# Angles ahead of the weights' low parts, early query transposes, squares and rotations in single operations

## The diff under test

The angle steps follow the index directly, ahead of the low parts of the key and value weights and of the tokens, and the cosines and sines follow two of the weights' high parts. The squares of the first query tile and of the third key tile are one ScalarE operation each, summed by a VectorE reduction; the other tiles keep one operation per head. A second scale table has its second half negated, so that a rotation is a single addition with the halves of one operand swapped. Queries of the first tile are transposed before the third key tile is projected, their high part is taken earlier, and two filler matmuls ahead of the scores are gone.

```diff
@@ GpSimd
-                if t >= 2:
-                    pool.wait_ge(kr_ready, 2 * (t - 1))
+                if t >= 2:
+                    pool.wait_ge(kr_ready, t - 1)
...
-            query_factor(0, 1)
-
...
+            sines(0)
             sines(1)
             key_sines(0)
-            sines(0)
+            query_factor(0, 1)
             key_factor(0, 2)
             key_sines(1)
             key_factor(1, 3)
+            mask_of(0)
             key_factor(2, 4)
-            mask_of(0)
             query_product(qm1, "C", 1, qm1_pool)
...
-            nc.gpsimd.tensor_tensor(o[:, :, 0, :], a[:, :, 0, :], b[:, :, 1, :], ALU.subtract).then_inc(qr_pool, 1)
-            nc.gpsimd.tensor_tensor(o[:, :, 1, :], a[:, :, 1, :], b[:, :, 0, :], ALU.add).then_inc(qr_pool, 1)
+            nc.gpsimd.tensor_tensor(o, a, b[:, :, ::-1, :], ALU.add).then_inc(qr_pool, 1)
@@ ScalarE
+            def query_squares(t):
+                act.wait_ge(q_out, t + 1)
+                nc.scalar.activation(sq[:], qrow[t][:], ACT.Square).then_inc(q_squares, 1)
+
+            def key_squares(t):
+                act.wait_ge(row_out, t + 1)
+                act.wait_ge(k_sums, G * (t - 1))
+                nc.scalar.activation(sqk[t % 2][:], kvrow[:, t, 0:NKV], ACT.Square).then_inc(k_squares, 1)
...
-            for k in range(KD - 1):
-                kv_weights_high(k)
...
+            for k in range(KD // 2):
+                kv_weights_high(k)
+            trigonometry()
+            kv_weights_high(KD // 2)
             token_high(0)
             kv_weights_high(KD - 1)
             queries_out(0)
-            query_sums(0, range(H // 2))
+            query_squares(0)
             token_high(1)
-            query_sums(0, range(H // 2, H))
+
+            nc.scalar.activation(warm[:, 1:2], half_pi[:], ACT.Exp)
             raw_rows(0)
             token_high(2)
-            act.wait_ge(angles, 1)
-            nc.scalar.activation(trig[:, 0], dist[:], ACT.Sin, bias=half_pi[:], scale=-1.0).then_inc(trig_ready, 1)
-            nc.scalar.activation(trig[:, 1], ang[:], ACT.Sin).then_inc(trig_ready, 1)
-
-            nc.scalar.activation(warm[:, 1:2], half_pi[:], ACT.Exp)
             key_sums(0)
             raw_rows(1)
             token_high(3)
+            query_high(0)
             key_sums(1)
+            positions_before()
+            queries_out(1)
...
             raw_rows(2)
-            key_sums(2)
-            positions_before()
-            query_high(0)
-            queries_out(1)
+            key_squares(2)
             for t in range(KQ):
                 key_high(t)
@@ VectorE
             dve.wait_ge(cst_in, 16)
-            weights_low(0)
+            nc.vector.tensor_scalar(sc_qk[:, 0, :], cst[:, C_QS:C_QS + HD], 1.0, SCALE, ALU.add, ALU.mult).then_inc(qk_scales, 1)
...
+            nc.vector.tensor_copy(sc_turned[:, :, 0:HALF], sc_qk[:, :, 0:HALF]).then_inc(qk_scales, 1)
+            nc.vector.tensor_scalar(sc_turned[:, :, HALF:HD], sc_qk[:, :, HALF:HD], -1.0, None, ALU.mult).then_inc(qk_scales, 1)
...
             nc.vector.scalar_tensor_tensor(out=dist[:], in0=ang[:], scalar=-1.0, in1=ang[:], op0=ALU.mult, op1=ALU.max).then_inc(angles, 1)
+            for k in range(KD - 1):
+                weights_low(k)
+            token_low(0)
+            weights_low(KD - 1)
...
-                nc.vector.tensor_tensor(o[:, :, 0, :], a[:, :, 0, :], b[:, :, 1, :], ALU.subtract).then_inc(done, 1)
-                nc.vector.tensor_tensor(o[:, :, 1, :], a[:, :, 1, :], b[:, :, 0, :], ALU.add).then_inc(done, 1)
+                nc.vector.tensor_tensor(o, a, b[:, :, ::-1, :], ALU.add).then_inc(done, 1)
...
-            token_low(2)
-            cosines(1)
-            key_cosines(0)
+            def query_sums(t):
+                dve.wait_ge(q_squares, 1)
+                nc.vector.tensor_reduce(ms[:, KT + t, :], sq[:].rearrange("p (h d) -> p h d", h=H), AX.X, ALU.add).then_inc(q_sums, 1)
+
+            def key_sums(t):
+                dve.wait_ge(k_squares, 1)
+                nc.vector.tensor_reduce(ms[:, t, 0:G], sqk[t % 2][:].rearrange("p (g d) -> p g d", g=G), AX.X, ALU.add).then_inc(k_reduced, 1)
+
             cosines(0)
             query_product(qm1, "C", cos_ready, qm1_ready)
+            query_product(qm2, "S", sin_ready, qm2_ready)
+            cosines(1)
+            token_low(1)
+            rotate_queries()
+            query_sums(0)
+            token_low(2)
+            key_cosines(0)
             rotate_keys(0)
-            query_product(qm2, "S", sin_ready, qm2_ready)
             key_cosines(1)
-            rotate_queries()
             token_low(3)
             scale_keys(0)
             rotate_keys(1)
             keep_old_keys(0)
+            query_low(0)
+            turn_scales(0)
+            scale_keys(1)
+            keep_old_keys(1)
             key_cosines(2)
             key_sines(2)
-            scale_keys(1)
+            key_sums(2)
             rotate_keys(2)
-            keep_old_keys(1)
             scale_keys(2)
-            query_low(0)
-            turn_scales(0)
@@ TensorE
             project_rows(1)
             transpose_tokens(3)
+            transpose_queries(0)
             project_rows(2)
-            transpose_queries(0)
+            transpose_keys(0)
             project_rows(3, range(2))
-            transpose_keys(0)
             project_rows(3, range(2, 3))
             transpose_keys(1)
             pe.wait_ge(k_sums, G * 2)
             pe.wait_ge(row_out, 2)
             transpose_keys(2)
             project_rows(3, range(3, KD))
-            keep_busy(pt_bank[1], 2)
-
```

More of the change, by code:

```diff
@@ L174, in build @@
         rope = {n: sp_(f"rope_{n}", [P, NA, HD]) for n in "CS"}
-        sc_qk = sp_("sc_qk", [P, 2, HD])
+        sc_qk, sc_turned = sp_("sc_qk", [P, 2, HD]), sp_("sc_turned", [P, 2, HD])
         ms, ms2 = [sp_(n, [P, KT + TT, H]) for n in ("ms", "ms2")]
@@ L218, in build @@
         q_ready, kv_ready, xgT_ready, xgh, xgl = [sem(n) for n in ("q_ready", "kv_ready", "xgT_ready", "xgh", "xgl")]
+        q_squares, k_squares, k_reduced = sem("q_squares"), sem("k_squares"), sem("k_reduced")
         q_out, q_sums, q_rstd, qm1_ready, qm1_pool, qm2_ready, qr_ready, qr_pool = [
@@ L274, in table @@
             return (halves(rope["CS"[e]][:, rows, :]), trig[:, e, rows, :].unsqueeze(2).to_broadcast(shape),
-                    halves(sc_qk[:, kind:kind + 1, :]).to_broadcast(shape))
+                    halves((sc_qk, sc_turned)[e][:, kind:kind + 1, :]).to_broadcast(shape))
         def half_of(w, half):
@@ L368, in key_sines @@
                 pool.wait_ge(row_out, t + 1)
-                pool.wait_ge(sin_ready, 1)
+                pool.wait_ge(sin_ready, 2)
                 if t >= 2:
-                    pool.wait_ge(kr_ready, 2 * (t - 1))
+                    pool.wait_ge(kr_ready, t - 1)
                 nc.gpsimd.tensor_tensor(km2[t % 2][:].rearrange("p (g d) -> p g d", g=G), kvrow[:, t, 0:NKV].rearrange("p (g d) -> p g d", g=G),
@@ L375, in key_factor @@
             def key_factor(t, step):
-                pool.wait_ge(k_sums, G * (t + 1))
+                pool.wait_ge(*((k_reduced, 1) if t == 2 else (k_sums, G * min(t + 1, 3))))
                 factor(t, G, step, k_rstd)
@@ L390, in query_factor @@
             def query_factor(t, step):
-                pool.wait_ge(q_sums, H * (t + 1))
+                pool.wait_ge(q_sums, H * t + 1)
                 factor(KT + t, H, step, q_rstd)
-            query_factor(0, 1)
             pool.wait_ge(trig_ready, 2)
-            pool.wait_ge(qk_scales, 2)
+            pool.wait_ge(qk_scales, 4)
             def sines(kind):
                 nc.gpsimd.tensor_tensor(*table(1, kind), ALU.mult).then_inc(sin_ready, 1)
+            sines(0)
             sines(1)
             key_sines(0)
-            sines(0)
+            query_factor(0, 1)
             key_factor(0, 2)
@@ L482, in query_sums @@
                 act.wait_ge(q_out, t + 1)
-                if t == 1:
-                    act.wait_ge(q_sums, H)
+                act.wait_ge(q_sums, 1)
                 for h in heads:
@@ L487, in query_sums, with trigonometry @@
                     nc.scalar.activation(sq[:, at], qrow[t][:, at], ACT.Square, accum_out=ms[:, KT + t, h:h + 1]).then_inc(q_sums, 1)
+            def query_squares(t):
[5 more added lines that the diff above has]
+                nc.scalar.activation(sqk[t % 2][:], kvrow[:, t, 0:NKV], ACT.Square).then_inc(k_squares, 1)
+            def trigonometry():
+                act.wait_ge(angles, 1)
+                nc.scalar.activation(trig[:, 0], dist[:], ACT.Sin, bias=half_pi[:], scale=-1.0).then_inc(trig_ready, 1)
+                nc.scalar.activation(trig[:, 1], ang[:], ACT.Sin).then_inc(trig_ready, 1)
             def token_high(t):
@@ L759, in _ @@
                                                  gb_f[:].unsqueeze(2).to_broadcast([P, KT, B]), ALU.is_equal))
-            weights_low(1)
```

(35 more changed lines are left out.)

## What the kernel has to compute

```python
q = rope(rms(x @ Wq.T), pos)                  # 8 heads of 64
k = rope(rms(x @ Wk.T), pos); v = x @ Wv.T    # 4 heads of 64
# rms(x) = x * rsqrt(mean(x*x) + 1e-6) * (1 + scale)
# rope: concat[x1*cos - x2*sin, x2*cos + x1*sin], x1, x2 the halves of a head
k_blocks = k_blocks.at[blk, :, off, :].set(k); v_blocks = v_blocks.at[blk, :, off, :].set(v)
p = softmax(where(allowed, (q @ k_all.T) / 16, -inf))   # a window of 256 positions
h = (p @ v_all) @ Wo.T
y = relu(h @ w_up + b_up + h @ a_up @ b_up2) @ w_down + b_down + (lora of it)
out = x + y
```

## Where the time went without the edit

| | |
|---|---|
| time, median of 3 (lowest, highest) | 126.36 us (126.17, 128.07) |
| the profiled execution's time, its span | 127.02 us, 125.2 us |
| spans of the 8 cores | 123.1 to 125.2 us |
| granted TensorE clock, all cores | 0.997 to 1.000 of full speed |
| busy: TensorE, VectorE, ScalarE, GpSimd | 94%, 83%, 54%, 49% of the span |
| 13.0 to 19.4 us, busy of VectorE | 2.43 of 6.40 us |
| 19.4 to 29.9 us, busy of TensorE, VectorE, ScalarE | 9.86, 9.86, 9.90 of 10.50 us |
| 29.9 to 35.0 us, busy of VectorE, ScalarE, GpSimd | 5.10, 3.82, 4.85 of 5.10 us |

### Its profile

How to read it: one execution, slowest core, us unless ns; L and a number is a source line. 1 busy time by engine, 2 the same in 40 slices (tenths; PEclk the granted TensorE clock), 3 DMA queues, 4 the chain that set the end, 5 groups by cost and what they waited for, 6 DMA issues and landing times.

```text
span 125.2 us, 2243 instructions; the slowest of 8 cores (123.1 to 125.2 us)
## 1 busy us (share of the span) xinstructions
PE 117.6 (94%) x752; PEld 100.1 (80%) x752; DVE 104.2 (83%) x237; ACT 68.0 (54%) x199; POOL 61.8 (49%) x67
## 2 busy tenths in 40 slices
PE   6976899997999999999999999999999999999990
PEld 6972356885688888887988999999999999988870
DVE  1799169899989766999999779999999999999032
ACT  4010069999677889997954656444444244442000
POOL 3303780589999319992484351333333946531000
PEclk9999999999999999999999999999999999999999
DMA  3979996469989600798940000545454500000004
GB/s 72 120 112 390 378 215 171 147 130 308 299 279 356 258 5 0 254 292 275 349 181 3 0 0 5 161 165 171 169 160 169 161 22 0 0 0 5 0 0 168
DMA packets 5915, 18.63 MB, mean 149 GB/s; under 512 B 688, under 2 KB 1328, under 8 KB 5520
## 3 DMA queue, kind: packets, MB, share of 16 engines
q1 hardware_dynamic: 5136, 16.69, 43.3%
q0 software_dynamic: 480, 1.57, 4.8%
q10 hardware_dynamic: 288, 0.22, 0.7%
HBM read 17.96 MB, written 0.52 MB: 148 GB/s over the span
## 4 chain that ended last, share of the span: by engine, by line
PE 69%; DMA 8%; DVE 7%; POOL 5%; issue 4%; ACT 2%; SPq 1%; DVEq 0%; POOLq 0%
PE bank L1002 47%; DMA wq_raw<-wq 8%; PE bank L1147 4%; PE bank L1029 4%; PE bank L1129 3%; PE bank L1019 3%; PE bank L1117 3%; POOL rstd L365 2%; DVE sm L906 2%; PE bank L1213 2%; POOL km L372 1%; POOL rope_S L399 1%; DVE xgTL L746 1%; PE bank L1070 1%; DVE pt L913 1%
## 5 line engine op out<-in xcount | busy, mean ns | idle before, releaser
L441 POOL TENSOR_TENSOR low<-full,high 128x512 fp32r<-128x512 f32 x16 | 21.0, 1314 | 30.0 <-ACT high L583 30.0
L583 ACT ACTIVATE high<-full 128x512 fp32r<-128x512 f32 x32 | 19.7, 632 | 22.4 <-DVE full L935 22.4
L940 DVE TENSOR_TENSOR low<-full,high 128x512 fp32r<-128x512 f32 x16 | 23.9, 1494 | 0.0
L1002 PE MATMUL bank<-x1H,high 128*128 128x256 f32 x64 | 18.4, 287 | 0.0
L1002 PE MATMUL bank<-x1H,low 128*128 128x256 f32 x64 | 18.0, 281 | 0.0
L1002 PE MATMUL bank<-x1L,high 128*128 128x256 f32 x64 | 17.9, 280 | 0.0
L935 DVE SCALAR_TENSOR_TENSOR full<-int,s_up 128x512 f32<-128x512 int32 x16 | 16.5, 1028 | 0.0
L1002 PEld LDWEIGHTS bank<-x1H,high 128*128 128x128 f32 x64 | 12.1, 188 | 1.0 <-POOL low L441 0.5
L1002 PE MATMUL bank<-high,x2H 128*128 128x512 f32 x32 | 12.6, 395 | 0.0
L1002 PE MATMUL bank<-high,x2L 128*128 128x512 f32 x32 | 12.6, 394 | 0.0
L935 DVE SCALAR_TENSOR_TENSOR full<-int,s_dn 128x512 f32<-128x512 int32 x16 | 12.6, 787 | 0.0
(11 more groups left out here) (175 smaller groups left out, 281.3 us busy)
## 6 DMA issues: line engine op xcount, KB each, us to landing
int<-w_steps SPq DMA_DIRECT2D x16, 512.0 KB, 8.8
wkv_raw<-wkv SPq DMA_DIRECT2D x2, 512.0 KB, 10.4
upB_raw<-up_b SPq DMA_DIRECT2D x1, 1024.0 KB, 8.6
s_up<-s_up_in SPq DMA_DIRECT2D x1, 1024.0 KB, 12.0
wo_raw<-wo SPq DMA_DIRECT2D x1, 1024.0 KB, 6.4
xT_raw<-xT SPq DMA_DIRECT2D x2, 256.0 KB, 7.4
wq_raw<-wq SPq DMA_DIRECT2D x2, 256.0 KB, 9.5
wq_raw<-wq SPq DMA_DIRECT2D x1, 512.0 KB, 11.1
```

Source lines behind the costliest of these rows:

```text
L441: nc.gpsimd.tensor_tensor(low_w, full_w, high_w.bitcast(F32), ALU.subtract).then_inc(low_up, 1)
L583: nc.scalar.activation(half_of(slots[j % SLOTS][HIGH], half), half_of(slots[j % SLOTS][FULL], half), ACT.Copy).then_inc(high, 1)
L940: nc.vector.tensor_tensor(low_w, full_w, high_w.bitcast(F32), ALU.subtract).then_inc(low_dn, 1)
L1002: mm = nc.tensor.matmul(dst, w, m, start=(first and i == 0), stop=(last and i == len(pairs) - 1))
```

## Forecast, written ahead of the run

It took the third key tile's chain to set the first score matmul, and the time to move with it: scores 0.3 us earlier, up to 0.8 if tighter; 126.36 - 0.4 gives 125.9 us, range 125.0 to 126.9 us.

## Measured

Run time went up by 6.2%.

The changed kernel takes 134.23 us (median of four) against 127.12 us for the kernel before, run beside it: ratio 1.0615, 95% interval 1.0556 to 1.0673. It is 6% slower; the forecast was 125.9 us. In some executions, of the kernel before too, the cores of one die ran longer than those of the other, up to 140 us and more; every ratio here leaves these out, so it need not equal the quotient of two medians.

The account below looks back on a forecast made before the run.

Parts of the forecast that it names:

- The time moves by as much as the first score matmul does: Ahead of the attention: the change acts between 13 and 36 us; the same work follows the first score matmul, at 35.22 us.
- The angle steps fit into VectorE's idle 3.5 us and cost nothing: VectorE idles 3.51 us up to 16.49 us; angle steps, longest 0.35 us, fit there; cosines and sines ready about 5 us earlier.
- The query transposes come early, at about 26 us, and delay the third tile's projection by 0.5 us: TensorE: queries transposed at about 26 instead of 29.88 us; third key tile projected from about 26.7 us, 0.5 us later.
- The third tile's scaling starts 0.3 us later, at 33.5 us: Third key tile: ScalarE's queue, squares, VectorE reduction and GpSimd factor put its scaling at about 33.5 us, 0.3 us later.
- The strongest way to slower: the mask runs late and delays the third factor, 0.8 us: GpSimd's mask, 1.83 us, runs late behind the positions; scores start 0.8 us later, total 127.2 us; no separate chance given.
- Two filler matmuls fewer ahead of the scores: TensorE ahead of the scores: two fillers gone, no separate size; listed among reasons scores start at about 34.9 us.

## Afterwards

### Why the prediction was wrong

The forecast was 125.9 us, a gain of 0.4 (126.36 less 0.4 is 125.96; the scores themselves were forecast 0.3 us earlier); measured were 134.23 us, 6% more than the kernel before. The main cause is the third key tile. Its way from projection to transposes grew from 4.35 to 6.58 us (medians over the cores), and TensorE, idle 3.6 us over it, came out at a lower clock, which made the stretch up to the second scores 2.0 us longer. That is 4.2 of the 6.7 us by which the medians of all stretches grew; the late start of the first key projection is 1.7, the projections another 0.7. On the slowest core it is 4.3 of 7.0 us, and 2.6 lie ahead of the end of the third tile's projection. With the order ahead of the third tile's factor put back as it was, its sums on ScalarE too, and nothing else, the kernel took 132.06 us, ratio 1.033, and the median core got 3.15 of its 6.45 us back, although GpSimd's mask then fell on the scaling and two cores still lost the clock.

- **The time moves by as much as the first score matmul does.** Half right. That matmul started at 40.49 instead of 35.22 us on the slowest cores, and from the second scores on nothing changed (87.5 and 87.6 us), but between first and second scores another 1.6 us went (2.54 to 4.17), because the clock was down. The step had no term for the clock.
- **The angle steps fit into VectorE's idle 3.5 us and cost nothing.** Wrong. The forecast priced the longest step alone, 0.35 us; with the scale tables and the steps ahead of them they kept VectorE from 13.2 to 17.5 us on the slowest core. It also took the idle time of one core, on which the weights land late; on another it was 2.36 us. Both the low parts on VectorE and cosines, third weights and tokens on ScalarE stood behind these steps; on the slowest core ScalarE waited 3.07 us. TensorE's first key projection moved from 18.04 to 19.75 us. With the angles first as the only change, the kernel took 128.69 us, 1.011 of the kernel before (0.999 to 1.024): this failure costs about 1.35 us on the median core and is not the main one. On two of eight cores it cost more, as the clock fell behind the longer wait and the projections took 11.5 us instead of 9.9; in the changed kernel the slowest core is one of two such (11.88 us).
- **The query transposes come early, at about 26 us, and delay the third tile's projection by 0.5 us.** Right in kind, off in time. They run without a wait and cost 0.36 us there, but on the slowest core they started at 28.49 us and the third tile's projection at 28.85 instead of 26.23 us, because everything behind the late first projection, and the clock that fell at its start, moved. From the first projection's start to the third's end it takes 10.63 us instead of 9.90 (medians); with the angles moved alone and the transposes left in place it was 9.91.
- **The third tile's scaling starts 0.3 us later, at 33.5 us.** The failed step. It started at 37.07 us on the slowest core, 3.9 us later, and took 1.41 us. About 2.6 of these 3.9 us were there when the tile's projection ended (31.83 instead of 29.25 us); the rest, and the longer scaling, come from two terms that the forecast lacked. First, the new reduction waits in VectorE's queue behind query work, the second tile's scaling and two products: the squares were there at 32.91 us, it started at 35.09. With the sums alone back on ScalarE the ratio was 1.032 instead of 1.0615. Second, GpSimd holds VectorE: a negation of 8 elements per partition lasted 1.02 us, up to the mask's end (on core 4, where it came just ahead of the mask, the second tile's scaling behind it lasted 1.17 us instead), and the third tile's scaling 1.41 us, up to 0.28 us behind a query product. With the mask and the products held until the scaling was done, they took 0.15 and 0.42 us, the way from projection to transposes 4.75 us, and the kernel 131.31 us, ratio 1.035. The two costs overlap, because what the mask holds stands ahead of the reduction, so their gains can't be added.
- **The strongest way to slower: the mask runs late and delays the third factor, 0.8 us.** The mask was a right suspect by another way: it was not late, as the factor's first step waited 1.90 us for the reduction after the mask had ended; it held VectorE for about 1 us. The price missed by far.
- **Two filler matmuls fewer ahead of the scores (matmuls that only keep TensorE busy) are a gain.** A small one, which the clock undid. From the third tile's transposes to the first scores it took 1.50 us before and 1.87 us after, but 1.28 us when the clock held there (medians). The idle time ahead cost that clock: with 14 fillers in it, nothing else altered, the kernel took 132.36 us, ratio 1.045, and the scores were 2.54 us apart again instead of 4.17.

On the clock: the granted clock of core 0 from 36.8 to 44.0 us was 0.59 behind 3.6 us of idle time, and 1.00 behind idle time that was filled (37.6 to 44.0 us). At the lower level 512-column matmuls followed each other at 0.43 us, at the full one at 0.23 us. The Trainium skill, "TensorE: Matmul & The Clock Gate", section "What's actually happening", names the two levels, 1.2 and 2.4 GHz; the trace agrees (0.43 against 0.23 us).

On GpSimd: the scaling, with two inputs in SBUF, waited and took 1.14 to 1.41 us, while the query low part, with one input in PSUM, took its 0.68 us beside a running GpSimd product. The Trainium skill, "Advanced Engine Details and Errata", section "GPSIMD Details", says that GpSimd shares a read and a write interface with VectorE and conflicts with VectorE instructions that run in a 2-port mode or have two SBUF inputs. The trace agrees, by these 1.14 to 1.41 us where 0.42 is usual. The negation, held for 1.02 us, has one SBUF input; in which mode it ran no run shows.

What no run shows alone: why the clock fell on some cores and held on others behind idle times of 1.5 to 2.2 us (ahead of the first projection it fell behind 1.92 us on core 4 and held behind 2.56 us on core 2), and what the early query transposes or the single rotations would bring without the rest.

### What to carry to other kernels

Before work is moved into an engine's idle time, add up all of its steps, and look at what the other engines wait for behind that work, on all cores: idle time that ends with a transfer differs from core to core. A sum that is split between two engines to save instructions joins the second engine's queue; look at what stands ahead of it there, and at whether a GpSimd operation runs beside a short VectorE operation on the critical chain. Where such a chain leaves TensorE idle for microseconds, price the clock behind it too: here 2.0 us on top of 2.2 us.

### What the runs showed of the hardware that was not expected

In these rows, of GpSimd's mask or query product and a VectorE operation from SBUF, whichever came first held the other, whatever the size: 8 elements per partition on VectorE took 1.02 us beside a mask of 1.01 us. In the kernel before it went the other way: the mask took 1.83 us beside VectorE's work, and the third scaling its 0.41 us. Not every GpSimd operation holds VectorE: beside the factors, which work on 4 or 8 columns and take 1.0 to 1.7 us, a VectorE addition with two SBUF inputs kept its 0.43 us. A reordering that only changes who comes first can thus lengthen the critical chain by a whole GpSimd operation.

Fillers that are to bridge a wait can become the wait when the clock is down: on one core 14 instructions took 3.24 us instead of 1.89. On the slowest core the last low part of the keys was done at 40.63 us, while the second scores started at 44.62 us, right behind the fillers. Whether the kernel would be faster without them no run shows.
